# Latent attention: the mask added by VectorE on the way to SBUF, both heads normalised by GpSimd

## The chip, the cores and the metric

The program runs on one core of a Trainium2 chip. The metric is the device time of one launch in microseconds, as a median of several runs. A profiled execution of the same program gives the trace that is read below.

## The reference, cut to what matters

The program computes four blocks one after the other over `x` of shape (16, 128, 256). The change touches the third only, an attention with latent queries and keys, a banded mask and 16 heads:

```
kv_c = kv @ W_kvc;  q_c = q @ W_dq                      # latent width 64 and 96
q_nope = q_c @ W_uq;  q_rope = rope(q_c @ W_qr)         # 16 heads
k_nope = kv_c @ W_uk; v = kv_c @ W_uv; k_rope = rope(kv_c @ W_kr)
scores = (q_nope . k_nope + q_rope . k_rope) / sqrt(128 + 64)
good = (k_ids <= seg_id) & (k_ids >= seg_id - 8)
scores = where(good, scores, -1e30)
out = softmax(scores) @ v @ W_o
```

The mask depends on the batch row, the query and the key, and not on the head.

## The kernel before

The stage is `phase_latent_attention`. Sixteen batches are worked in four groups of `GROUP` = 4, and the 16 heads in 8 pairs, so the stage is 32 steps, here called pairs 0 to 31; `S = it * PAIRS + i` numbers them. One tile is 128 queries by 4 batches of 128 keys, 128x512 in f32. The first and the last group are written out, the two between run in a hardware loop (`Fori`). Every engine has its own program in written order, and semaphores tie them.

For pair S, TensorE (`pe_pass`) does in this order: the scores of both heads of S (`pe_scores`: four products a head, each of which shows as two passes in the trace, and then the mask, a product of the identity with `z.mask` that adds into the same bank), the transposition of head 0 of pair S-1 (`pe_turn`, h = 0), the rotated query part and the query of head 0 of pair S+2, the transposition of head 1 of S-1, the query of head 1 of S+2, the sixteen passes of values of S-1 (`pe_values`), and twelve products with the output weights for S-2 (`pe_out`). Both transpositions write one bank, `pT_ps`. So that of head 1 waits until ScalarE has copied head 0 out (`pT_out`):

```
            if h == 1:
                pe.wait_ge(pT_out, 2 * S + 1)
```

ScalarE (`act_pass`) does in this order: four exponentials of head 0 of S, one a batch, with the sums; the two copies of the transposed tiles of S-1 (`act_turn`); four exponentials of head 1 of S; the value copy of S-1. Since the order is fixed, the copy of head 0 comes only after the exponentials of head 0.

VectorE (`ve_pass`) takes the maxima of both heads out of the scores' banks (L1733), turns and scales the queries of S+2 (`ve_rot` L1686, `ve_cos` L1693), takes reciprocals of the sums (`ve_rec` L1704), normalises head 1 (`ve_norm_odd` L1708), and makes the low part of the values (`ve_values` L1712). Once in each group it also copies the group's values (L1718), adds the output of the group before to `X` (L1725), and in the last group it takes statistics (L744).

GpSimd (`pool_pass`) normalises head 0 (L1780) and then adds the rotated part to both queries of S+2 (`pool_sum`, L1773). `rot` is a single buffer: `ve_rot` of the next pair waits until both sums are done.

An earlier stage, the plain attention (tiles named b_), adds its mask on VectorE from PSUM to SBUF (L571), takes the maxima from SBUF (L575), and has its exponentials read and write SBUF (L522).

Of the kernel before, what the change touches and what calls it, by code (L numbers as in the profile page):

```python
# [5 lines left out]
F32 = mybir.dt.float32  # L6
# [3 lines left out]
ALU = mybir.AluOpType  # L10
ACT = mybir.ActivationFunctionType
X_AXIS = mybir.AxisListType.X
ds = bass.ds

P = 128
# [3 lines left out]
GROUP = 4  # L19
# [6 lines left out]
PAIRS = HEADS // 2  # L26
# [39 lines left out]
def over_groups(a):  # L66

    return a.unsqueeze(2).broadcast_to([P, GROUP, P])
# [1449 lines left out]
def phase_latent_attention(nc, e, z, qc_hi, qc_lo, fn):  # L1518
# [3 lines left out]
    AHEAD = 2  # L1522
    with ExitStack() as ctx:
        def sb(name, shape, dt=F32):
            return ctx.enter_context(nc.sbuf_tensor(f"t_{name}", shape, dt))

        def sem(name):
            return ctx.enter_context(nc.semaphore(f"t_{name}"))
# [3 lines left out]
        q = sb("q", [P, 2, 2, GW])  # L1532
        prob = sb("prob", [P, 2, 2, GROUP, P])
# [3 lines left out]
        nmax, sums, rec = (sb(n, [P, 2, 2, GROUP]) for n in ("nmax", "sums", "rec"))  # L1537
        bank = [ctx.enter_context(nc.psum_tensor(f"t_bank{i}", [P, GW], F32)) for i in range(8)]
        b_ps, a_ps, pT_ps, sc_ps, wo_ps = bank[0], bank[1:3], bank[3], bank[4:6], bank[6:8]
        c_ps = b_ps  # L1540

        rot_proj, rot_done, q_proj, cos_done, q_sum = (sem(n) for n in ("rot_proj", "rot_done", "q_proj", "cos_done", "q_sum"))
        scores_done, max_done, exp_done, rec_done, norm_even, norm_odd = (
            sem(n) for n in ("scores_done", "max_done", "exp_done", "rec_done", "norm_even", "norm_odd"))
        pT_done, pT_out, pv_done, c_hid, c_lod, wo_done, added, val_in = (
            sem(n) for n in ("pT_done", "pT_out", "pv_done", "c_hid", "c_lod", "wo_done", "added", "val_in"))

        def shifted(it, i, by, first, last):

            n = i + by  # L1550
            if n < 0:
                return None if first else (it - 1, n + PAIRS)
            if n >= PAIRS:
                return None if last else (it + 1, n - PAIRS)
            return it, n

        def known_before(it, i, n):

            return isinstance(it, int) and it * PAIRS + i < n
# [20 lines left out]
        def pe_scores(pe, it, i):  # L1580
            S = it * PAIRS + i
            for h in range(2):
                pe.wait_ge(q_sum, 2 * S + h + 1)
                if not known_before(it, i, 1):
                    pe.wait_ge(exp_done, GROUP * (2 * S - 1 + h))
                for b in range(GROUP):
                    c = slice(b * P, (b + 1) * P)
                    keys = (it * GROUP + b) * P
                    at = slice(keys, keys + P) if isinstance(it, int) else ds(keys, P)
                    pe.matmul(sc_ps[h][:, c], q[:, i % 2, h, c], z.key[:, h, at], start=(b == 0), stop=False,  # L1590
                              skip_group_check=True)
                pe.matmul(sc_ps[h][:].rearrange("p (b k) -> p b k", b=GROUP), e.ident_r[:],
                          z.mask[:, ds(it * GROUP, GROUP)], start=False, stop=True, skip_group_check=True)\
                    .then_inc(scores_done, 1)

        def pe_turn(pe, it, i, h):
            S = it * PAIRS + i
# [57 lines left out]
        def act_exp(act, it, i, h):  # L1655
            S = it * PAIRS + i
            act.wait_ge(max_done, 2 * S + h + 1)
            for b in range(GROUP):
                act.activation(prob[:, i % 2, h, b], sc_ps[h][:, b * P:(b + 1) * P], ACT.Exp, bias=nmax[:, i % 2, h, b:b + 1],  # L1659
                               accum_out=sums[:, i % 2, h, b:b + 1]).then_inc(exp_done, 1)  # L1660

        def act_turn(act, it, i, h):
# [18 lines left out]
        def ve_rot(ve, it, i):  # L1681
            S = it * PAIRS + i
            ve.wait_ge(rot_proj, S + 1)
            if not known_before(it, i, 1):
                ve.wait_ge(q_sum, 2 * S)
            ve.tensor_tensor(by_batch(rot[:]), by_batch(b_ps[:]), table(T_SIN_Q), ALU.mult).then_inc(rot_done, 1)  # L1686

        def ve_cos(ve, it, i, h):
            S = it * PAIRS + i
            ve.wait_ge(q_proj, 2 * S + h + 1)  # L1690
            if not known_before(it, i, AHEAD):
                ve.wait_ge(scores_done, 2 * (S - AHEAD) + h + 1)
            ve.tensor_tensor(by_batch(q[:, i % 2, h]), by_batch(a_ps[h][:]), table((T_EVEN, T_ODD)[h]), ALU.mult).then_inc(cos_done, 1)  # L1693
# [4 lines left out]
        def by_batch(a):  # L1698
            return a.rearrange("p (b c) -> p b c", b=GROUP)

        def ve_rec(ve, it, i, h):
            S = it * PAIRS + i
            ve.wait_ge(exp_done, GROUP * (2 * S + h + 1))
            ve.reciprocal(rec[:, i % 2, h], sums[:, i % 2, h]).then_inc(rec_done, 1)  # L1704

        def ve_norm_odd(ve, it, i):
            ve.wait_ge(rec_done, 2 * (it * PAIRS + i) + 2)
            ve.tensor_tensor(prob[:, i % 2, 1], prob[:, i % 2, 1], over_groups(rec[:, i % 2, 1]), ALU.mult).then_inc(norm_odd, 1)  # L1708

        def ve_values(ve, it, i):  # L1710
            ve.wait_ge(c_hid, it * PAIRS + i + 1)
            ve.tensor_tensor(c_lo[:, i % 2], c_ps[:], c_hi[:, i % 2].bitcast(F32), ALU.subtract).then_inc(c_lod, 1)  # L1712

        def ve_group_values(ve, it, first):

            if not first:
                ve.wait_ge(pv_done, it * PAIRS)
            ve.tensor_copy(val[:].rearrange("p b c -> p (b c)"),  # L1718
                           z.val[:, ds(it * GROUP, GROUP)].rearrange("p b c -> p (b c)")).then_inc(val_in, 1)
# [7 lines left out]
        def ve_pass(ve, it, first=False, last=False):  # L1727
            for i in range(PAIRS):
                S = it * PAIRS + i
                before, ahead = shifted(it, i, -1, first, last), shifted(it, i, AHEAD, first, last)  # L1730
                for h in range(2):
                    ve.wait_ge(scores_done, 2 * S + h + 1)
                    ve.tensor_reduce(nmax[:, i % 2, h], by_batch(sc_ps[h][:]), X_AXIS, ALU.max, negate=True).then_inc(max_done, 1)  # L1733
                if ahead:
                    ve_rot(ve, *ahead)
                    ve_cos(ve, *ahead, 0)
                ve_rec(ve, it, i, 0)
                if ahead:
                    ve_cos(ve, *ahead, 1)
                ve_rec(ve, it, i, 1)  # L1740
                ve_norm_odd(ve, it, i)
                if before:
                    ve_values(ve, *before)
                if i == 0:
                    ve_group_values(ve, it, first)
                if i == 1 and not first:
                    ve_add(ve, it - 1)
                if i >= 2 and last:
                    if i == 2:
                        ve.wait_ge(added, 2 * (GROUPS - 1))  # L1750
                    if i < 6:
                        done = early_statistics(ve, e.stats, e.X, i - 2, 4)
                    if i == 5:
                        fn.link(ve, done)
                    if i == 6:
                        fn.aggregate(ve, e.stats, range(EARLY))
                    if i == 7:
                        fn.invert(ve, slice(0, EARLY))

        def pool_sum(pool, it, i, h):  # L1760

            S = it * PAIRS + i
            rows = slice(KVC, P) if h == 0 else slice(0, ROPE)
            pool.wait_ge(rot_done, S + 1)
            pool.wait_ge(cos_done, 2 * S + h + 1)

            if h == 1:
                pool.wait_ge(q_sum, 2 * S + 1)
            elif not known_before(it, i, 1):
                pool.wait_ge(q_sum, 2 * S)  # L1770
                if not known_before(it, i, AHEAD):
                    pool.wait_ge(norm_even, S - AHEAD + 1)
            pool.tensor_tensor(q[rows, i % 2, h], q[rows, i % 2, h], rot[rows, :], ALU.add).then_inc(q_sum, 1)  # L1773

        def pool_pass(pool, it, first=False, last=False):
            for i in range(PAIRS):
                S = it * PAIRS + i
                ahead = shifted(it, i, AHEAD, first, last)
                pool.wait_ge(rec_done, 2 * S + 1)
                pool.tensor_tensor(prob[:, i % 2, 0], prob[:, i % 2, 0], over_groups(rec[:, i % 2, 0]), ALU.mult).then_inc(norm_even, 1)  # L1780
                if ahead:
                    pool_sum(pool, *ahead, 0)
                    pool_sum(pool, *ahead, 1)
# [740 lines left out]
```

## Time and profile before

| | us |
|---|---|
| median of 3 runs | 1614.22 |
| lowest and highest | 1611.99, 1614.25 |
| the profiled execution, its own time | 1615.21 |
| its span | 1613.4 |
| mean granted clock of TensorE, share of full | 0.963 |

The profile page gives TensorE 1484.7 us busy of the span (92%), VectorE 856.8, ScalarE 650.1 and GpSimd 638.8. Times below are in us from the start of the span; in the trace PE is TensorE's products, PEld its weight loads, DVE VectorE, ACT ScalarE, POOL GpSimd. Matmuls are pipelined, so a row's length is not its price: what counts is from one start to the next.

### The profile page before, as it was taken

The page shows a single profiled execution, that of the slowest core. Times are in us where ns is not written, and L with a number is a line of the kernel's source. Part 1 is how long each engine was busy: PE and PEld are TensorE (multiplying, and loading weights), DVE is VectorE, ACT ScalarE, POOL GpSimd, SP SyncE. Part 2 cuts the span into 40 slices and gives each one's busy share as a digit, 9 for nine tenths or more (in the row PEclk, how much of TensorE's full clock was granted, in tenths as well). Part 3 has the DMA queues.
Part 4 walks back from the last instruction along what each step waited for, and adds up shares of the span by engine and source line. Part 5 has one row for each costly group of instructions (what it writes and reads, how often), then busy time and mean ns, then how long its engine had stood idle before and what let it go on. Part 6 is the DMA issues. An engine that isn't in the chain of part 4 may idle for free. (4 is left out here: it accounts for less than half of the span.)

```text
span 1613.4 us, 25780 instructions
## 1 busy us (share of the span) xinstructions
PE 1484.7 (92%) x9484; PEld 1319.1 (82%) x9484; DVE 856.8 (53%) x1647; ACT 650.1 (40%) x1880; POOL 638.8 (40%) x498
## 2 busy tenths in 40 slices
PE   4399999999999986999999999968999999969997
PEld 4379999989999975888888888855898999858886
DVE  4733343434345765534334344456666667678885
ACT  2244544444444543322222222224455555544442
POOL 4123431231244530365454636332544444225553
PEclk9789999999999997999999999979999999989998
DMA  6020210000000003123231312141000000000000
GB/s 215 0 102 1 79 52 3 1 28 27 1 1 1 1 1 102 34 81 111 63 113 59 114 59 65 52 135 52 1 2 1 1 0 1 2 1 11 13 14 17
DMA packets 29974, 65.19 MB, mean 40 GB/s; under 512 B 4852, under 2 KB 11316, under 8 KB 28216
## 3 DMA queue, kind: packets, MB, share of 16 engines
q1 hardware_dynamic: 29032, 61.15, 11.7%
q10 hardware_dynamic: 848, 2.76, 0.5%
q8 instruction: 61, 1.00, 0.3%
q14 instruction: 33, 0.27, 0.1%
HBM read 61.66 MB, written 2.24 MB: 40 GB/s over the span
## 5 line engine op out<-in xcount | busy, mean ns | idle before, releaser
L1112 POOL TENSOR_TENSOR in_lo<-inner,in_hi 128x512 fp32r<-128x512 f32 x100 | 129.3, 1293 | 247.7 <-ACT in_hi L1054 247.7
L1087 DVE TENSOR_TENSOR gated<-m_bank,spread_cw 128x512 f32<-128x512 f32 x100 | 69.1, 691 | 216.8 <-ACT m_bank L1049 216.8
L1049 ACT ACTIVATE m_bank<-m_bank 128x512 f32<-128x512 f32 x100 | 58.1, 582 | 298.9 <-PE m_bank L829 298.8
L616 POOL TENSOR_TENSOR b_prob<-b_prob,b_rec 128x512 f32<-128x512 f32 x64 | 66.7, 1042 | 251.9 <-DVE b_rec L581 251.9
L827 PE MATMUL m_bank<-m_hT_hi,m_hi 128*128 128x512 f32 x400 | 160.9, 402 | 2.3 <-DVE gated L1087 2.3
L829 PE MATMUL m_bank<-m_hT_hi,m_lo 128*128 128x512 f32 x400 | 160.2, 401 | 0.0
L828 PE MATMUL m_bank<-m_hT_lo,m_hi 128*128 128x512 f32 x400 | 160.2, 400 | 0.0
L522 ACT ACTIVATE b_prob<-b_prob,b_nmax 128x128 f32<-128x128 f32 x256 | 99.3, 389 | 89.2 <-DVE b_nmax L575 89.2
L1659 ACT ACTIVATE t_prob<-t_bank,t_nmax 128x128 f32<-128x128 f32 x256 | 90.5, 369 | 90.7 <-DVE t_nmax L1733 90.7
L827 PE MATMUL b_ring<-hT_hi,w_hi 128*128 128x512 f32 x256 | 107.7, 421 | 5.3 <-DVE ao_lo L550 2.8
L827 PE MATMUL m_bank<-m_hi,in_hi 128*128 128x256 f32 x400 | 112.4, 281 | 0.0
L828 PE MATMUL m_bank<-m_lo,in_hi 128*128 128x256 f32 x400 | 111.6, 279 | 0.0
L829 PE MATMUL m_bank<-m_hi,in_lo 128*128 128x256 f32 x400 | 111.4, 279 | 0.0
L1773 POOL TENSOR_TENSOR t_q<-t_q,t_rot 64x512 f32<-64x512 f32 x64 | 88.7, 1387 | 44.2 <-DVE t_q L1693 37.7
L829 PE MATMUL b_ring<-hT_hi,w_lo 128*128 128x512 f32 x256 | 102.0, 399 | 0.0
L828 PE MATMUL b_ring<-hT_lo,w_hi 128*128 128x512 f32 x256 | 101.5, 397 | 0.0
L571 DVE TENSOR_TENSOR b_prob<-b_sc,causal 128x512 f32<-128x512 f32 x64 | 44.1, 691 | 102.7 <-PE b_sc L445 102.5
L544 DVE COPY v<-b_ring 128x512 f32<-128x512 f32 x64 | 44.3, 692 | 96.8 <-PE b_ring L829 96.8
L829 PEld LDWEIGHTS m_bank<-m_hT_hi,m_lo 128*128 128x128 f32 x400 | 76.4, 191 | 18.7
L827 PEld LDWEIGHTS m_bank<-m_hT_hi,m_hi 128*128 128x128 f32 x400 | 76.5, 191 | 17.0 <-DVE gated L1087 2.7
L1780 POOL TENSOR_TENSOR t_prob<-t_prob,t_rec 128x512 f32<-128x512 f32 x32 | 33.3, 1041 | 139.0 <-DVE t_rec L1704 139.0
L828 PEld LDWEIGHTS m_bank<-m_hT_lo,m_hi 128*128 128x128 f32 x400 | 76.4, 191 | 13.8
(314 smaller groups left out, 4392.7 us busy)
## 6 DMA issues: line engine op xcount, KB each, us to landing
spread_cw<-cw_rows SPq DMA_DIRECT2D x104, 128.0 KB, 2.9
m_raw<-in_w_moe SPq DMA_DIRECT2D x20, 384.0 KB, 3.7
w_raw<-in_w_attn SPq DMA_DIRECT2D x6, 1024.0 KB, 5.0
spread_cw<-cw_rows SPq DMA_DIRECT2D x16, 224.0 KB, 2.9
fw_raw<-in_w_ffn SPq DMA_DIRECT2D x1, 3072.0 KB, 10.1
spread_cw<-cw_rows SPq DMA_DIRECT2D x16, 192.0 KB, 2.8
spread_cw<-cw_rows SPq DMA_DIRECT2D x16, 160.0 KB, 2.8
X<-in_x SPq DMA_DIRECT2D x4, 512.0 KB, 12.1
```

Source lines behind the costliest of these rows:

```text
L522: act.activation(prob[:, h, b], prob[:, h, b], ACT.Exp, bias=nmax[:, j % 2, h, b:b + 1], accum_out=sums[:, j % 2, h, b:b + 1]).then_inc(ex ...
L544: ve.tensor_copy(v[:, j % 2, t:t + 2].rearrange("p t c -> p (t c)"), ring[u % RING][:]).then_inc(v_out, 1)
L571: ve.tensor_tensor(prob[:, h], sc_ps[h][:].rearrange("p (b m) -> p b m", b=GROUP), w.causal[:].unsqueeze(1).broadcast_to([P, GROUP, P]), A ...
L616: pool.tensor_tensor(prob[:, h], prob[:, h], over_groups(rec[:, j % 2, h]), ALU.mult).then_inc(norm_done, 1)
L827: pe.matmul(out, l_hi, r_hi, start=start, stop=False, skip_group_check=True)
L828: pe.matmul(out, l_hi, r_lo, start=False, stop=False, skip_group_check=True)
L829: return pe.matmul(out, l_lo, r_hi, start=False, stop=stop, skip_group_check=True)
L1049: act.activation(g_ps[i % 2][:], g_ps[i % 2][:], ACT.Silu).then_inc(silu_done, 1)
L1087: ve.tensor_tensor(gated[:, par], g_ps[par][:], spread_cw[:, j], ALU.mult).then_inc(gated_done, 1)
L1112: pool.tensor_tensor(in_lo[:, i % RING], inner[:, i % 2], in_hi[:, i % RING].bitcast(F32), ALU.subtract).then_inc(in_lod, 1)
L1659: act.activation(prob[:, i % 2, h, b], sc_ps[h][:, b * P:(b + 1) * P], ACT.Exp, bias=nmax[:, i % 2, h, b:b + 1], accum_out=sums[:, i % 2, ...
L1773: pool.tensor_tensor(q[rows, i % 2, h], q[rows, i % 2, h], rot[rows, :], ALU.add).then_inc(q_sum, 1)
```

## The change

The mask is no longer a product on TensorE. VectorE adds it while it moves the scores from PSUM into `prob` in SBUF, takes the maxima from there, and the exponentials work on `prob` in place. The bank of scores is then free once the add is done, not once the exponentials are. VectorE no longer normalises head 1; GpSimd does it, ahead of the two sums.

```diff
@@ pe_scores
-                    pe.wait_ge(exp_done, GROUP * (2 * S - 1 + h))
+                    pe.wait_ge(masked, 2 * S - 1 + h)
...
-                    pe.matmul(sc_ps[h][:, c], q[:, i % 2, h, c], z.key[:, h, at], start=(b == 0), stop=False,
-                              skip_group_check=True)
-                pe.matmul(sc_ps[h][:].rearrange("p (b k) -> p b k", b=GROUP), e.ident_r[:],
-                          z.mask[:, ds(it * GROUP, GROUP)], start=False, stop=True, skip_group_check=True)\
-                    .then_inc(scores_done, 1)
+                    mm = pe.matmul(sc_ps[h][:, c], q[:, i % 2, h, c], z.key[:, h, at], start=(b == 0), stop=(b == GROUP - 1),
+                                   skip_group_check=True)
+                mm.then_inc(scores_done, 1)
@@ act_exp
-                act.activation(prob[:, i % 2, h, b], sc_ps[h][:, b * P:(b + 1) * P], ACT.Exp, bias=nmax[:, i % 2, h, b:b + 1],
+                act.activation(prob[:, i % 2, h, b], prob[:, i % 2, h, b], ACT.Exp, bias=nmax[:, i % 2, h, b:b + 1],
@@ new
+        def ve_mask(ve, it, i, h):
+            S = it * PAIRS + i
+            ve.wait_ge(scores_done, 2 * S + h + 1)
+            if not known_before(it, i, 2):
+                ve.wait_ge(pT_done, 2 * (S - 2) + h + 1)
+            ve.tensor_tensor(prob[:, i % 2, h], by_batch(sc_ps[h][:]), z.mask[:, ds(it * GROUP, GROUP)].bitcast(F32),
+                             ALU.add).then_inc(masked, 1)
+            ve.wait_ge(masked, 2 * S + h + 1)
+            ve.tensor_reduce(nmax[:, i % 2, h], prob[:, i % 2, h], X_AXIS, ALU.max, negate=True).then_inc(max_done, 1)
@@ ve_pass
-                    ve.wait_ge(scores_done, 2 * S + h + 1)
-                    ve.tensor_reduce(nmax[:, i % 2, h], by_batch(sc_ps[h][:]), X_AXIS, ALU.max, negate=True).then_inc(max_done, 1)
+                    ve_mask(ve, it, i, h)
...
-                ve_norm_odd(ve, it, i)
@@ pool_sum
-                    pool.wait_ge(norm_even, S - AHEAD + 1)
+                    pool.wait_ge(norm_odd, S - AHEAD + 1)
@@ pool_pass
+                pool.wait_ge(rec_done, 2 * S + 2)
+                pool.tensor_tensor(prob[:, i % 2, 1], prob[:, i % 2, 1], over_groups(rec[:, i % 2, 1]), ALU.mult).then_inc(norm_odd, 1)
```

How the order moves is shown at three places. First TensorE at the end of pair 1 and the start of pair 2 (lines of before with -, of after with +; 1604 and 1602, 1621 and 1619 are the same line before and after):

```order
-L1604 MATMUL t_bank<-ident,t_prob 128x128 x4
-L827 MATMUL t_bank<-qc_hi,l_wa_hi 128x512
-L828 MATMUL t_bank<-qc_lo,l_wa_hi 128x512
-L829 MATMUL t_bank<-qc_hi,l_wa_lo 128x512
-L1621 MATMUL t_bank<-t_pT,t_val 128x128 x8
-L1590 MATMUL t_bank<-l_key,t_q 128x128 x4
-L1592 MATMUL t_bank<-l_mask,ident_r 128x512
-L1590 MATMUL t_bank<-l_key,t_q 128x128 x4
-L1592 MATMUL t_bank<-l_mask,ident_r 128x512
-L1604 MATMUL t_bank<-ident,t_prob 128x128 x4
```

```order
+L1602 MATMUL t_bank<-ident,t_prob 128x128 x4
+L827 MATMUL t_bank<-qc_hi,l_wa_hi 128x512
+L828 MATMUL t_bank<-qc_lo,l_wa_hi 128x512
+L829 MATMUL t_bank<-qc_hi,l_wa_lo 128x512
+L1619 MATMUL t_bank<-t_pT,t_val 128x128 x8
+L1590 MATMUL t_bank<-l_key,t_q 128x128 x8
+L1602 MATMUL t_bank<-ident,t_prob 128x128 x4
```

The two mask products are gone and nothing else has moved on TensorE. Next VectorE over one whole pair, before:

```order
L1733 TENSOR_REDUCE t_nmax<-t_bank 128x4 x2
L1686 TENSOR_TENSOR t_rot<-t_bank,l_tab 128x512
L1693 TENSOR_TENSOR t_q<-t_bank,l_tab 128x512
L1704 RECIPROCAL t_rec<-t_sums 128x4
L1693 TENSOR_TENSOR t_q<-t_bank,l_tab 128x512
L1704 RECIPROCAL t_rec<-t_sums 128x4
L1708 TENSOR_TENSOR t_prob<-t_prob,t_rec 128x512
L1712 TENSOR_TENSOR t_c_lo<-t_bank,t_c_hi 128x512
```

And after, for a pair of the first group:

```order
L1711 TENSOR_TENSOR t_prob<-t_bank,l_mask 128x512
L1714 TENSOR_REDUCE t_nmax<-t_prob 128x4
L1711 TENSOR_TENSOR t_prob<-t_bank,l_mask 128x512
L1714 TENSOR_REDUCE t_nmax<-t_prob 128x4
L1684 TENSOR_TENSOR t_rot<-t_bank,l_tab 128x512
L1691 TENSOR_TENSOR t_q<-t_bank,l_tab 128x512
L1702 RECIPROCAL t_rec<-t_sums 128x4
L1691 TENSOR_TENSOR t_q<-t_bank,l_tab 128x512
L1702 RECIPROCAL t_rec<-t_sums 128x4
L1718 TENSOR_TENSOR t_c_lo<-t_bank,t_c_hi 128x512
```

An add now stands ahead of each of the two maxima, and the normalisation of head 1 is gone. Last GpSimd over one pair, before and after:

```order
L1780 TENSOR_TENSOR t_prob<-t_prob,t_rec 128x512
L1773 TENSOR_TENSOR t_q<-t_q,t_rot 64x512 x2
```

```order
L1784 TENSOR_TENSOR t_prob<-t_prob,t_rec 128x512
L1786 TENSOR_TENSOR t_prob<-t_prob,t_rec 128x512
L1777 TENSOR_TENSOR t_q<-t_q,t_rot 64x512 x2
```

The second normalisation stands between the first and the sums, so the sums now come after the reciprocal of head 1.

## Rows read from the trace of the kernel before

**Rows 1.** Busy time by stretch, pairs 8 to 15: engines, PEclk, DMA share, GB/s.

```profile
1202.90:1271.20 68.30, 68.15 (x502) 61.92 (x501) 44.31 (x76) 36.74 (x152) 30.59 (x24) 1.00 0.01 1
```

**Rows 2.** TensorE's timeline: first scores of pair 2 and of pair 30.

```profile
1149.40 0.62 PE L1590 MATMUL t_bank<-l_key,t_q 128*128 128x128 f32 x4
...
1390.10 0.39 PE L1590 MATMUL t_bank<-l_key,t_q 128*128 128x128 f32 x2
```

**Rows 3.** TensorE's timeline through pair 9, and the start of pair 10.

```profile
1209.51 1.05 PE L1590 MATMUL t_bank<-l_key,t_q 128*128 x8
1210.32 0.47 PE L1592 MATMUL t_bank<-l_mask,ident_r 128*128 x1
1210.63 1.05 PE L1590 MATMUL t_bank<-l_key,t_q 128*128 x8
...
1213.12 0.40 PE L828 MATMUL t_bank<-qc_lo,l_wa_hi 96*128 x1
1213.36 0.40 PE L829 MATMUL t_bank<-qc_hi,l_wa_lo 96*128 x1
1213.70 0.63 PE L1604 MATMUL t_bank<-ident,t_prob 128*128 128x128 f32 x4
...
1218.09 0.50 PE L1590 MATMUL t_bank<-l_key,t_q 128*128 x3
```

**Rows 4.** VectorE and ScalarE in the same pair 9.

```profile
1210.83 0.69 DVE L1733 TENSOR_REDUCE t_nmax<-t_bank 128x4 f32<-128x512 f32 x1 [0.20 <-PE t_bank L1592]
1211.56 0.37 ACT L1659 ACTIVATE t_prob<-t_bank,t_nmax 128x128 f32<-128x128 f32 x1 [2.68 <-DVE t_nmax L1733]
1212.94 0.61 ACT L1664 ACTIVATE t_pT<-t_bank 128x512 f32<-128x512 f32 x1
```

**Rows 5.** The plain attention's mask add and maxima, by line: ns min/median/max.

```profile
L571 DVE TENSOR_TENSOR b_prob<-b_sc,causal x64: 673/692/693, 98.4 to 593.5; 128x512 f32<-128x512 f32 x64
L575 DVE TENSOR_REDUCE b_nmax<-b_prob x64: 674/676/678, 99.9 to 594.7; 128x4 f32<-128x512 f32 x64
```

**Rows 6.** ScalarE there: the first of eight exponentials, and what follows the eight.

```profile
303.40 0.40 ACT L522 ACTIVATE b_prob<-b_prob,b_nmax 128x128 f32<-128x128 f32 x1 [2.51 <-DVE b_nmax L575]
...
306.50 2.02 ACT L514 ACTIVATE qk<-b_ring 128x512 f32<-128x512 f32 x4
```

**Rows 7.** VectorE, an instruction and the next, which waits for its result.

```profile
1105.01 0.68 DVE L1397 TENSOR_TENSOR k_uqT<-k_bank,l_tab 128x512 f32<-128x512 f32 x1
1105.79 0.69 DVE L1400 TENSOR_TENSOR k_uqT<-k_uqT 128x512 f32<-128x512 f32 x1
```

**Rows 8.** By line: VectorE's normalisation of head 1, ns min/median/max.

```profile
L1708 DVE TENSOR_TENSOR t_prob<-t_prob,t_rec x32: 691/1078/1445, 1139.5 to 1405.3; 128x512 f32<-128x512 f32 x32
```

**Rows 9.** GpSimd's second sum and VectorE's group copy after pair 8.

```profile
1208.67 1.54 POOL L1773 TENSOR_TENSOR t_q<-t_q,t_rot 64x512 f32<-64x512 f32 x1
...
1209.60 1.03 DVE L1718 COPY t_val<-l_val 128x768 f32 x1
```

**Rows 10.** VectorE at the end of pair 9 and the start of pair 10.

```profile
1216.39 0.18 DVE L1704 RECIPROCAL t_rec<-t_sums 128x4 f32<-128x4 f32 x1 [0.63 <-ACT t_prob L1659]
...
1218.42 1.29 DVE L1725 TENSOR_TENSOR X<-t_bank,X 128x512 f32 x2
1219.63 0.68 DVE L1733 TENSOR_REDUCE t_nmax<-t_bank 128x4 f32<-128x512 f32 x1
```

**Rows 11.** GpSimd's normalisation over the stage: count, busy, mean ns, idle before it.

```profile
L1780 POOL TENSOR_TENSOR t_prob<-t_prob,t_rec 128x512 f32<-128x512 f32 x32 | 33.3, 1041 | 139.0 <-DVE t_rec L1704 139.0
```

**Rows 12.** Two stretches of the last stage, columns as in the first group.

```profile
1427.00:1440.00 13.00, 10.85 (x46) 8.14 (x46) 8.07 (x26) 5.35 (x9) 1.97 (x1) 1.00 0.00 0
1440.00:1460.00 20.00, 13.82 (x74) 11.44 (x73) 16.76 (x29) 6.47 (x12) 8.20 (x6) 0.83 0.00 1
```

**Rows 13.** The sixteen value passes of pair 0, behind an idle stretch of TensorE.

```profile
1144.84 0.63 PE L1604 MATMUL t_bank<-ident,t_prob 128*128 128x128 f32 x4 [2.79 <-ACT t_pT L1664]
...
1146.00 3.57 PE L1621 MATMUL t_bank<-t_pT,t_val 128*128 128x128 f32 x16
```

More of the change, by code:

```diff
@@ L1542, in phase_latent_attention @@
         rot_proj, rot_done, q_proj, cos_done, q_sum = (sem(n) for n in ("rot_proj", "rot_done", "q_proj", "cos_done", "q_sum"))
-        scores_done, max_done, exp_done, rec_done, norm_even, norm_odd = (
-            sem(n) for n in ("scores_done", "max_done", "exp_done", "rec_done", "norm_even", "norm_odd"))
+        scores_done, masked, max_done, exp_done, rec_done, norm_even, norm_odd = (
+            sem(n) for n in ("scores_done", "masked", "max_done", "exp_done", "rec_done", "norm_even", "norm_odd"))
         pT_done, pT_out, pv_done, c_hid, c_lod, wo_done, added, val_in = (
@@ L1704, in ve_rec @@
             ve.reciprocal(rec[:, i % 2, h], sums[:, i % 2, h]).then_inc(rec_done, 1)
-        def ve_norm_odd(ve, it, i):
-            ve.wait_ge(rec_done, 2 * (it * PAIRS + i) + 2)
-            ve.tensor_tensor(prob[:, i % 2, 1], prob[:, i % 2, 1], over_groups(rec[:, i % 2, 1]), ALU.mult).then_inc(norm_odd, 1)
+        def ve_mask(ve, it, i, h):
[7 more added lines that the diff above has]
+            ve.tensor_reduce(nmax[:, i % 2, h], prob[:, i % 2, h], X_AXIS, ALU.max, negate=True).then_inc(max_done, 1)
         def ve_values(ve, it, i):
```

## The prediction

> **What bounds the kernel now.** I read the busy time by stretch first. In the stretch that holds pairs 8 to 15, TensorE is busy 68.15 of 68.30 us at full clock [rows 1], and by that alone the stage looks bound by TensorE, so that work taken off it would be time won. The timeline of one pair says something narrower. Let T be the start of a pair's first score pass. In pair 9 T is 1209.51 and the next pair starts at 1218.09, so a pair takes 8.58 [rows 3]; from pair 2 to pair 30 it is (1390.10 - 1149.40) / 28 = 8.60 [rows 2].
>
> Now follow, in the same pair, what the transposition of head 1 (of the pair before) waits for. The scores of head 0 with their mask product end at 1210.32 + 0.47 = 1210.79 [rows 3]. VectorE's maxima start 0.04 later, at 1210.83, and ScalarE's first exponential at 1211.56, 0.73 after that. Four exponentials take until 1212.94, which is 1.38. Then ScalarE copies the transposed tile of head 0 in 0.61, until 1213.55 [rows 4]. TensorE's transposition of head 1 starts at 1213.70, 0.15 behind the copy. TensorE itself would have been ready a little earlier: the last query product starts at 1213.36 and its like before it took 0.24 from start to start, which gives 1213.60 [rows 3]. So TensorE idles 0.10 there, and the chain from scores over maxima, exponentials and copy back to TensorE is already the longer of two nearly equal ways. It takes 4.19 from T, and everything TensorE has behind the transposition, 4.39, follows in a row. The 8.58 is their sum. The chain that sets the time is thus TensorE, VectorE, ScalarE, TensorE in every pair, with next to no slack.
>
> **The change part by part, pairs 2 to 31.** These are 30 pairs; each has the transposition of head 1 behind the exponentials of head 0 of its own turn.
>
> *The mask products.* From the first pass of head 0 to that of head 1 are 1.12, and eight passes that span 1.05 with the last one's 0.275 of length in it are spaced (1.05 - 0.275) / 7 = 0.11, so eight take 0.89 [rows 3]. A mask product costs TensorE 0.23, two of them 0.47 a pair, 15.0 for 32 pairs. Both lie ahead of the transposition of head 1, where TensorE waits anyway; its part of the gain is a longer wait. On the chain the removal is worth more directly: the scores of head 0 end at T + 1.05 in place of T + 1.28, a gain of 0.23.
>
> *The add.* It is not in this stage's trace; the plain attention has the same operation, PSUM plus a table in SBUF to SBUF, at 0.692 [rows 5]. The maxima behind it wait for its result. Such a pair of VectorE instructions starts 0.78 apart [rows 7]. Bounds: 0.69 if there were no gap, 0.78 with this one. I take 0.78.
>
> *The maxima* read SBUF in place of PSUM: 0.676 [rows 5] against 0.69 [rows 4], a gain of 0.015. The Trainium skill, "VectorE: DVE Perf Modes", section on the TRN2 errata, gives VectorE a fixed cost of 120 cycles from PSUM and 58 from SBUF; by that an instruction from SBUF would be some 0.065 shorter, and my sum 1.5 us less. The two rows differ by 0.015 only, and I go by them.
>
> *The exponentials* read SBUF in place of PSUM. The plain attention's eight start at 303.40 and what follows starts at 306.50, so they are 0.3875 apart and four take 1.55 [rows 6], against 1.38 now: plus 0.17. The bound from below is no difference, plus 0.
>
> Sum on the chain: - 0.23 + 0.78 - 0.015 + 0.17 = 0.70 a pair. Bounds: - 0.23 + 0.69 - 0.015 + 0 = 0.45 and 0.70 itself. The period becomes 8.58 + 0.70 = 9.28. TensorE, ready at T + 4.09 - 0.47 = T + 3.62, waits until T + 4.89, so 1.27 a pair against 0.10 now. Thirty pairs give + 21.0, bounds + 13.5 and + 21.0.
>
> *The normalisation of head 1.* It leaves VectorE (1.08, [rows 8]) and costs GpSimd 1.04 more [rows 11]. I cost it at nothing, for what covers it: its tile is wanted by the transposition in the next pair at T' + 4.89, T' being that pair's start. The reciprocal of head 1 starts at T + 6.88 now [rows 10], and 0.87 later after the change (0.70 and the longer exponentials of head 1, 0.17), at T + 7.75. GpSimd normalises some 0.25 later, until T + 9.05 = T' - 0.23: 5.1 of slack. Behind it on GpSimd stand the two sums, at most 1.54 each [rows 9], until T + 12.2 = T' + 2.9; next late would be the rotated query part, which reuses `rot` and which VectorE, after two adds and two maxima from T' + 1.09, reaches at about T' + 3.8. That leaves 0.9. Without that cover, each 0.1 too late would only eat into VectorE's own slack before its values, not into TensorE's wait at T + 4.89. The removal from VectorE buys nothing either: VectorE waits for TensorE at the start of nearly every pair.
>
> *VectorE's extra work between pairs.* The add must start at T + 1.09, where the maxima now start at T + 1.32, so what VectorE does in between has 0.23 less room. After pair 9 it adds to `X` from 1218.42 and the maxima start at 1219.63, which is 1.54 after 1218.09, so 0.22 late already [rows 3, 10]. After the change they come 0.45 late, 0.23 more, in three groups: + 0.7. The group copy ends at 1210.63, 0.42 behind the end of GpSimd's sum at 1208.67 + 1.54 = 1210.21, although it began at 1209.60 [rows 9]: it waits for GpSimd. After the change GpSimd's first sum would end near T' + 1.1, the copy near T' + 1.5, and the add start 0.3 late, in three groups: + 1.0, bounds 0 and + 2.5. Pairs 0 and 1, where the pipeline fills, I take at nothing, bounds - 0.5 and + 0.7.
>
> Sum: 21.0 + 0.7 + 1.0 = + 22.7. The profiled execution took 1615.2, so 1637.9; it stands 1.0 above the median of the runs, so 1636.9, and I say 1637.
>
> **The rivals.**
>
> *TensorE is the bound and the add is hidden.* For it speaks the busy share [rows 1]. It would give 0.47 a pair, 1614.2 - 15 = 1599. Against it: TensorE's wait of 0.10 in each pair. It decides only where the chain does not grow, and there the add would have to cost under 0.08, with exponentials from SBUF at their dearer price, against 0.69 on every row. Chance 5%.
>
> *The chain grows less.* Add and maxima overlap, or exponentials from SBUF cost no more: + 13.5 to + 18, 1628 to 1632. Against it stand 64 instructions of each kind in the plain attention [rows 5, 6]. It is the low part of my forecast's own range, 10%.
>
> *GpSimd holds VectorE up.* The normalisation of head 1 takes 0.69 at its fastest and 1.08 in the median, with GpSimd at work beside it [rows 8]. After the change GpSimd's sums run beside the add and the maxima of head 0. If each of the two, or one of them, lost 0.39, it would be 30 x 0.39 = + 12 or more, 1649. Against it: the slow one reads two tiles in SBUF, while add and maxima read one each. Chance 6%.
>
> *TensorE's clock falls.* Its stall grows from 0.10 to 1.27 in 9.28, so it would be busy 86%. Behind a wait of 2.8 the sixteen value passes of pair 0 took 3.57 [rows 13], where 16 x 0.11 = 1.8 is usual, a loss of 1.8. In the last stage a stretch with TensorE busy 10.85 of 13.00 kept the full clock, and one with 13.82 of 20.00 had 0.83 [rows 12]; 86% lies above the one that kept it. Once a group the fall costs 4 x 1.8 = + 7, 1644; once a pair + 54, 1691. The Trainium skill, "TensorE: Matmul & The Clock Gate", section on a second failure mode, tells of a kernel whose TensorE idles briefly and often and whose clock goes back and forth; that is this rival. Chance 7%.
>
> **How the numbers follow.** My forecast with its low part has 80%, the fast rival 5%, GpSimd's hold 6%, the clock 7%, and 2% are left to a gain and a loss that meet. The range reaches down to the lower bound of the chain, 1614.2 + 13.5 = 1628, and up past the group copy's bound (1638.5) to the clock rival's cheap case, 1644. A measurement of this kernel can tell a change of 0.2%, about 3 us. Faster 6%, the same 3%, slower 91%.
>
> **What the changed profile would show.** A pair takes 9.28 and not 8.58; ScalarE's first exponential starts at T + 2.6 (now T + 2.05); the transposition of head 1 waits 1.27 for ScalarE's copy and stands among the waits with some 38 us in all; the exponentials are 0.3875 apart; GpSimd's second normalisation has no one waiting for it. I am wrong if the period falls towards 8.0, if the maxima or the add last 1.0 or more beside GpSimd, or if the granted clock of the stage is under 1.

## The result and the profile after

The changed kernel took 1637.9 us in the median of 4 runs (1637.0 to 1640.1), against 1613.1 for the kernel before beside it (1610.9 to 1614.3). The ratio is 1.016, with a 95% interval of 1.0141 to 1.0178, so it is slower by 25 us. The forecast was 1637, range 1628 to 1644. The profiled execution took 1640.1, with a span of 1638.3 and a mean clock of 0.959.

The first two views are the busy times of the whole span and of the stretch that holds about pairs 8 to 15 (engines, PEclk, DMA share, GB/s), which answers to [rows 1].

```profile
PE 1476.0 (90%) x9420; PEld 1313.2 (80%) x9420; DVE 860.9 (53%) x1679; ACT 658.2 (40%) x1880; POOL 664.5 (41%) x530
...
1206.00:1280.00 74.00, 64.68 (x486) 59.07 (x485) 46.51 (x83) 38.86 (x152) 36.55 (x33) 1.00 0.01 1
```

TensorE lost 64 mask products, but also its full load: 64.68 of 74.00 us, 87%, where it had 68.15 of 68.30. Its clock stayed full. The longest wait of TensorE's products in the stage says what it now waits for (us in total, times, longest).

```profile
PE t_bank L1602 <- ACT t_pT L1662: 39.2, 31, 2.5
```

L1602 is the transposition (L1604 before), L1662 ScalarE's copy of a transposed tile. This wait was 5.6 us in 3 places before. Now an ordinary pair, number 12, on the three engines of the chain; it answers to [rows 3, 4].

```profile
1242.62 1.95 PE L1590 MATMUL t_bank<-l_key,t_q 128*128 x16
...
1246.00 0.39 PE L829 MATMUL t_bank<-qc_hi,l_wa_lo 96*128 x1
1247.44 0.63 PE L1602 MATMUL t_bank<-ident,t_prob 128*128 128x128 f32 x4 [1.05 <-ACT t_pT L1662]
...
1251.83 0.61 PE L1590 MATMUL t_bank<-l_key,t_q 128*128 x4
```

```profile
1243.72 0.69 DVE L1711 TENSOR_TENSOR t_prob<-t_bank,l_mask 128x512 f32<-128x512 f32 x1 [1.00 <-PE t_bank L1590]
1244.44 0.69 DVE L1714 TENSOR_REDUCE t_nmax<-t_prob 128x4 f32<-128x512 f32 x1
```

```profile
1245.16 0.40 ACT L1657 ACTIVATE t_prob<-t_prob,t_nmax 128x128 f32<-128x128 f32 x1 [3.17 <-DVE t_nmax L1714]
...
1246.72 0.57 ACT L1662 ACTIVATE t_pT<-t_bank 128x512 f32<-128x512 f32 x1
```

With T = 1242.62 the add starts at T + 1.10, the maxima 0.72 later, the exponentials 0.72 later, the copy 1.56 later, and the transposition of head 1 0.72 behind the copy's start, at T + 4.82. Before it stood at T + 4.19 [rows 3]. What follows takes 1251.83 - 1247.44 = 4.39, as before. The pair takes 9.20 in place of 8.58. The last query product starts at 1246.00, so that TensorE was ready at 1246.23 and idled 1.2.

From pair 2 to pair 30 the stage answers to [rows 2] as follows; the last two rows are the starts of pair 30 and of pair 31.

```profile
1149.36 0.61 PE L1590 MATMUL t_bank<-l_key,t_q 128*128 128x128 f32 x4
...
1409.83 0.39 PE L1590 MATMUL t_bank<-l_key,t_q 128*128 128x128 f32 x2
...
1420.02 0.39 PE L1590 MATMUL t_bank<-l_key,t_q 128*128 128x128 f32 x2
```

That is 260.5 us in 28 pairs, 9.30 each, against 240.7 and 8.60: 19.8 of the 24.9 us by which the span grew. The rest, from the same traces: pairs 0 and 1 take 2.5 less (13.45 against 15.92), pair 30 takes 2.2 more (10.19 against 8.00), pair 31 to the last product of the stage 2.2 more (16.86 against 14.68), and what follows the stage 0.8 more. The code ahead of the stage took 2.4 more. It is the same code, and reached pair 0 at 1135.91 against 1133.48; in the traces of all eleven kernels, which share it, that start lies between 1132.6 and 1135.9. So these 2.4 are scatter and not a cost of the change.

### The profile page after: what moved, and what is told of

It is laid out like the page before. It is cut to its first block and busy times, and to the rows that moved or that the text cites. A ratio compares the mean times of both kernels' runs of the same rounds, so it can differ in the third digit from the quotient of the medians.

```text
span 1638.3 us, 25778 instructions
## 1 busy us (share of the span) xinstructions
PE 1476.0 (90%) x9420; PEld 1313.2 (80%) x9420; DVE 860.9 (53%) x1679; ACT 658.2 (40%) x1880; POOL 664.5 (41%) x530
## 3 DMA queue, kind: packets, MB, share of 16 engines
q1 hardware_dynamic: 29032, 61.15, 11.5%
## 5 line engine op out<-in xcount | busy, mean ns | idle before, releaser
L1657 ACT ACTIVATE t_prob<-t_prob,t_nmax 128x128 f32<-128x128 f32 x256 | 99.2, 390 | 106.5 <-DVE t_nmax L1714 106.5
L1777 POOL TENSOR_TENSOR t_q<-t_q,t_rot 64x512 f32<-64x512 f32 x64 | 81.7, 1276 | 44.0 <-DVE t_q L1691 34.3
L827 PE MATMUL b_wo<-w_hi,ao_hi 128*128 128x256 f32 x256 | 75.8, 296 | 4.6 <-DVE ao_lo L550 4.6
## 6 DMA issues: line engine op xcount, KB each, us to landing
fw_raw<-in_w_ffn SPq DMA_DIRECT2D x1, 3072.0 KB, 10.1
```

What stands on the lines that cost most here:

```text
L827: pe.matmul(out, l_hi, r_hi, start=start, stop=False, skip_group_check=True)
L1657: act.activation(prob[:, i % 2, h, b], prob[:, i % 2, h, b], ACT.Exp, bias=nmax[:, i % 2, h, b:b + 1], accum_out=sums[:, i % 2, h, b:b + 1 ...
```

## The experiments

Each was timed against the kernel before on the same chip. Ratios are to the kernel before, with 95% intervals.

| kernel | median us | ratio |
|---|---|---|
| changed | 1637.9 | 1.0160 (1.0141 to 1.0178) |
| e1_add_only | 1650.5 | 1.0227 (1.0205 to 1.0249) |
| e2_norm_only | 1613.0 | 0.9986 (0.9971 to 1.0000) |
| e3_copy_first | 1595.6 | 0.9879 (0.9861 to 0.9897) |
| e4_copy_first_before | 1605.6 | 0.9941 (0.9926 to 0.9957) |
| e5_no_mask | 1606.3 | 0.9943 (0.9928 to 0.9959) |
| e6_add_in_psum | 1630.3 | 1.0099 (1.0078 to 1.0120) |
| e7_both_adds_first | 1669.3 | 1.0335 (1.0311 to 1.0360) |
| e8_add_only_copy_first | 1600.6 | 0.9928 (0.9902 to 0.9954) |
| e9_psum_copy_first | 1595.6 | 0.9907 (0.9882 to 0.9932) |

The kernel before took 1613.1 beside the changed kernel, 1614.3 beside e1 to e4, 1615.4 beside e5 to e7, and 1612.8 beside e8 and e9. Times of different groups therefore compare only to within about 2 us; the ratios do not have this flaw.

### The chain, without touching the work: e3 and e4

My theory was that TensorE, VectorE, ScalarE and TensorE form a chain that ends in ScalarE's copy of head 0, and that this copy is late only by its place behind four exponentials. e3 is the changed kernel with two lines exchanged:

```diff
@@ act_pass
-                act_exp(act, it, i, 0)
                 if before:
                     act_turn(act, *before, 0)
+                act_exp(act, it, i, 0)
+                if before:
                     act_turn(act, *before, 1)
```

> The changed kernel, but ScalarE copies the transposed head 0 of the pair before ahead of the exponentials of head 0, not behind them. Nothing is taken away; the copy only no longer waits for the chain. Theory: TensorE's wait of some 1.2 us a pair goes, TensorE's own work bounds the pair at about 8.0 us, 1593 to 1598. Rival (the add costs because VectorE has more to do, or the stall sits elsewhere): the time stays at 1630 or above. Rival (clock): the same, with less than full clock in the stage.

It took 1595.6, 42 us less than the changed kernel and less than the kernel before (ratio 0.988). TensorE and ScalarE in an ordinary pair of it:

```profile
1230.53 1.95 PE L1590 MATMUL t_bank<-l_key,t_q 128*128 x16
...
1234.14 0.60 PE L1602 MATMUL t_bank<-ident,t_prob 128*128 128x128 f32 x4
...
1238.50 0.72 PE L1590 MATMUL t_bank<-l_key,t_q 128*128 x5
```

```profile
1232.96 0.60 ACT L1662 ACTIVATE t_pT<-t_bank 128x512 f32<-128x512 f32 x1 [3.06 <-PE t_bank L1602]
1233.45 0.39 ACT L1657 ACTIVATE t_prob<-t_prob,t_nmax 128x128 f32<-128x128 f32 x1
```

The copy now stands at T + 2.43, the transposition of head 1 at T + 3.61 with no wait, and the pair takes 7.97. The stretch with these pairs shows TensorE without a gap at full clock:

```profile
1206.00:1270.00 64.00, 63.99 (x488) 59.65 (x487) 45.50 (x84) 38.24 (x152) 36.84 (x32) 1.00 0.01 1
```

No instruction was removed. So in these pairs the add does not cost by its work on VectorE, and the clock, full here and in the changed kernel, is not what the change lost.

e4 makes the same exchange in the kernel before.

> The same exchange in the kernel before. Theory: only the 0.1 us a pair that TensorE waits there is won, some 3 us, 1609 to 1612. Rival (the exchange is worth much by itself, whatever the mask does): 1600 or below.

It took 1605.6, ratio 0.994, about 9 us less, three times what I expected. Its two first scores, of pair 9 and pair 10:

```profile
1204.35 1.06 PE L1590 MATMUL t_bank<-l_key,t_q 128*128 x8
...
1212.79 0.27 PE L1590 MATMUL t_bank<-l_key,t_q 128*128 x1
```

A pair takes 8.44, and so does every one from 2 to 29. The kernel before has 8.60 on average, so 28 x 0.16 = 4.4 come from there: the 0.10 to 0.14 of each pair and the lateness of VectorE's extra work behind pairs 9, 17 and 25, which no longer reaches TensorE. Another 3.7 come from pair 1, which takes 7.9 in place of 11.6. There the copy of head 0 had been very late (the wait of 2.79 in [rows 13]), and the value passes behind the wait had been slow: they take 2.02 here in place of 3.57, so 1.6 of the 3.7 are the clock. I had left pair 1 out. The difference 8.44 - 7.97 = 0.47 between e4 and e3 is the price of the two mask products where TensorE is the bound, as the prediction read it from their spacing.

### The two parts apart: e1 and e2

e1 is the add with head 1 still normalised on VectorE.

```diff
@@ ve_pass, the changed kernel
                 ve_rec(ve, it, i, 1)
+                ve_norm_odd(ve, it, i)
@@ pool_pass
-                pool.wait_ge(rec_done, 2 * S + 2)
-                pool.tensor_tensor(prob[:, i % 2, 1], prob[:, i % 2, 1], over_groups(rec[:, i % 2, 1]), ALU.mult).then_inc(norm_odd, 1)
@@ pool_sum
-                    pool.wait_ge(norm_odd, S - AHEAD + 1)
+                    pool.wait_ge(norm_even, S - AHEAD + 1)
```

> The changed kernel with the normalisation of head 1 back on VectorE: the mask's part of the change alone. Theory (the chain scores, add, maxima, exponentials, copy, transposition of head 1 sets the pair): a pair still takes about 9.20 us, and the time is that of the whole change, 1635 to 1639. Rival (GpSimd's second normalisation costs something, by holding up the sums or VectorE): the time falls well below, 1620 to 1630.

It took 1650.5, 13 us more than the whole change (11 by the ratios); neither theory had that. e2 is the other part, the reverse edit in the kernel before.

```diff
@@ ve_pass, the kernel before
-                ve_norm_odd(ve, it, i)
@@ pool_pass
+                pool.wait_ge(rec_done, 2 * S + 2)
+                pool.tensor_tensor(prob[:, i % 2, 1], prob[:, i % 2, 1], over_groups(rec[:, i % 2, 1]), ALU.mult).then_inc(norm_odd, 1)
@@ pool_sum
-                    pool.wait_ge(norm_even, S - AHEAD + 1)
+                    pool.wait_ge(norm_odd, S - AHEAD + 1)
```

> The kernel before with head 1 normalised by GpSimd, the mask still a product: the other part alone. Theory: nothing waits for it, 1613 to 1615. Rival (GpSimd's part of the change costs): several us more, 1618 or above.

It took 1613.0, ratio 0.9986 (0.9971 to 1.0000): nothing that can be told from no change. An ordinary pair takes 8.57. So the move alone is worth about nothing, and with the add it is worth 13 us. VectorE's timeline of e1 shows why; the first rows are an ordinary pair, the last ones a pair in which VectorE also takes statistics.

```profile
1245.05 1.78 DVE L1706 TENSOR_TENSOR t_prob<-t_prob,t_rec 128x512 f32<-128x512 f32 x1
1246.75 0.68 DVE L1722 TENSOR_TENSOR t_c_lo<-t_bank,t_c_hi 128x512 fp32r<-128x512 f32 x1
1247.48 0.69 DVE L1715 TENSOR_TENSOR t_prob<-t_bank,l_mask 128x512 f32<-128x512 f32 x1
...
1386.06 1.81 DVE L1706 TENSOR_TENSOR t_prob<-t_prob,t_rec 128x512 f32<-128x512 f32 x1
1387.79 0.68 DVE L1722 TENSOR_TENSOR t_c_lo<-t_bank,t_c_hi 128x512 fp32r<-128x512 f32 x1
1388.39 1.06 DVE L744 BATCH_NORM_STATS2 stats<-X 128x6 f32<-128x256 f32 x3
1389.37 0.67 DVE L1715 TENSOR_TENSOR t_prob<-t_bank,l_mask 128x512 f32<-128x512 f32 x1
```

The normalisation lasts 1.8, because GpSimd's second sum starts just ahead of it, at 1244.99, and runs until 1246.28; the normalisation ends 0.55 behind that sum (the rows are in the last section). In the ordinary pair the add still comes at T + 1.09 (T = 1246.39 in the same trace), with no room left, and the pair takes 9.20 as in the changed kernel. Where anything more stands on VectorE the add is late: here it starts at T + 1.97, T being this row of TensorE:

```profile
1387.40 0.39 PE L1590 MATMUL t_bank<-l_key,t_q 128*128 128x128 f32 x2
```

The four pairs with statistics then take 10.3, 10.0, 10.1 and 10.1 against 9.5, 9.2, 9.2 and 9.2 in the changed kernel: 3.4 us. Pair 1 takes 3.6 more, pairs 10 and 18 (behind the addition to `X`) 2.2 and 0.6, and pair 30 2.1. The sum is 11.9, by which the stage of e1 is longer from the start of pair 0 to that of pair 31 (296.0 against 284.1). A part of it comes with long value passes, so with the clock: they take 2.39 in pair 1, 2.81 in pair 10 and 3.62 in pair 30, where 1.95 is usual (3.43 in pair 30 of the changed kernel).

e8 asks the same once TensorE doesn't wait for the chain: e1 with the exchange of e3.

> The add alone (head 1 normalised by VectorE), with ScalarE's copy of head 0 ahead of the exponentials. It asks whether the move of the normalisation matters once TensorE no longer waits for the chain. VectorE then has two adds, two maxima, three table products, a normalisation that lasts up to 1.8 us beside GpSimd's sums, and the values, near 7.5 us in a pair of 8.0. Theory (the normalisation costs where VectorE's room runs out): above the version with both parts, which took 1595.6, by 2 to 15 us, 1598 to 1611. Rival (the normalisation costs nothing once the chain is off the path): 1594 to 1597.

It took 1600.6, ratio 0.9928 (0.9902 to 0.9954), 5 us above e3, and the two intervals lie just apart (e3 ends at 0.9897, e8 begins at 0.9902). The times alone are weak evidence, for e9 below, which has both parts too, has an interval that overlaps with that of e8. The traces say more: from pair 0 to pair 31 e8 takes 252.9 and e3 247.0. Ordinary pairs take 7.97 in both, and 4.9 of the 5.9 lie in pairs 9, 10, 17, 18 and 25 to 29, where more stands on VectorE. That is in the range of the theory: the move of the normalisation is worth some 5 us there and 13 us where TensorE waits for the chain.

### The size of the terms: e5, e6, e7

e5 leaves out the mask and adds nothing, so its output is not the reference's: the reductions and exponentials are those of the kernel before.

```diff
@@ pe_scores, the kernel before
-                    pe.matmul(sc_ps[h][:, c], q[:, i % 2, h, c], z.key[:, h, at], start=(b == 0), stop=False,
-                              skip_group_check=True)
-                pe.matmul(sc_ps[h][:].rearrange("p (b k) -> p b k", b=GROUP), e.ident_r[:],
-                          z.mask[:, ds(it * GROUP, GROUP)], start=False, stop=True, skip_group_check=True)\
-                    .then_inc(scores_done, 1)
+                    mm = pe.matmul(sc_ps[h][:, c], q[:, i % 2, h, c], z.key[:, h, at], start=(b == 0), stop=(b == GROUP - 1),
+                                   skip_group_check=True)
+                mm.then_inc(scores_done, 1)
```

> The kernel before without any mask (neither product nor add; everything else as before). It prices the product. Theory of the chain: only the 0.23 us of head 0's product lie on it, 30 x 0.23 = 7 us less, 1605 to 1608. Rival (TensorE's work is the bound): both products count, 32 x 0.47 = 15 us less, 1597 to 1600.

It took 1606.3, 9 us less, and an ordinary pair 8.35: 0.23 less, the share of head 0's product alone. That speaks for the chain and against TensorE's work as the bound. The second product's 0.24 went into a longer wait: the transposition of head 1 starts 0.58 behind the last query product, where it was 0.34 before.

e6 adds in PSUM, in place.

```diff
@@ the changed kernel
-            ve.tensor_tensor(prob[:, i % 2, h], by_batch(sc_ps[h][:]), z.mask[:, ds(it * GROUP, GROUP)].bitcast(F32),
+            ve.tensor_tensor(by_batch(sc_ps[h][:]), by_batch(sc_ps[h][:]), z.mask[:, ds(it * GROUP, GROUP)].bitcast(F32),
-            ve.tensor_reduce(nmax[:, i % 2, h], prob[:, i % 2, h], X_AXIS, ALU.max, negate=True).then_inc(max_done, 1)
+            ve.tensor_reduce(nmax[:, i % 2, h], by_batch(sc_ps[h][:]), X_AXIS, ALU.max, negate=True).then_inc(max_done, 1)
-                act.activation(prob[:, i % 2, h, b], prob[:, i % 2, h, b], ACT.Exp, bias=nmax[:, i % 2, h, b:b + 1],
+                act.activation(prob[:, i % 2, h, b], sc_ps[h][:, b * P:(b + 1) * P], ACT.Exp, bias=nmax[:, i % 2, h, b:b + 1],
```

The scores' bank is again free only after the exponentials, as before the change.

> The changed kernel, but the add writes back into its PSUM bank, and maxima and exponentials read PSUM as before the change. It prices the exponentials' source. Theory: four exponentials take 1.38 in place of 1.55 us on the chain, 30 x 0.17 = 5 us less than the changed kernel, 1631 to 1635, if the add into PSUM lasts as long. Rival (the source doesn't matter, the length of ScalarE's instructions is off the path): 1637 to 1639.

It took 1630.3, 0.6 points of ratio under the changed kernel. ScalarE in one pair of it:

```profile
1241.64 0.37 ACT L1657 ACTIVATE t_prob<-t_bank,t_nmax 128x128 f32<-128x128 f32 x1 [3.19 <-DVE t_nmax L1712]
...
1243.03 0.61 ACT L1662 ACTIVATE t_pT<-t_bank 128x512 f32<-128x512 f32 x1
```

Four exponentials take 1.39 in place of 1.56, and an ordinary pair 9.08 in place of 9.20. The 0.17 were right; the copy behind them is 0.04 longer again. From pair 2 to pair 30 this gives 28 x 0.14 = 4.0 us, somewhat less than the 5 expected, and the time is just under the range. The span of the profiled execution is 8.5 us shorter: 2.1 of the rest lie ahead of the stage, where the code is the same, and 2.3 behind the start of pair 31, 1.5 of them in its value passes (2.01 in place of 3.49).

e9 is e6 with the exchange of e3.

> The version that adds in PSUM, with ScalarE's copy of head 0 ahead of the exponentials. Theory (TensorE's own work now bounds a pair at 7.97 us, and the exponentials' source is off the path): as the version that adds into SBUF, 1594 to 1597. Rival (shorter exponentials still count, or the bank held until the exponentials are done makes TensorE wait): away from it by 3 us or more, either way.

It took 1595.6, as e3 did to the tenth (that the last digit agrees is luck, as the ratios 0.9907 and 0.9879 show), and an ordinary pair 7.97. With the chain off the path the 0.17 is worth nothing.

e7 keeps the work of the changed kernel and does both adds ahead of both maxima.

```diff
@@ ve_pass, the changed kernel (ve_mask now ends with the add, ve_max is its reduction)
                 for h in range(2):
                     ve_mask(ve, it, i, h)
+                for h in range(2):
+                    ve_max(ve, it, i, h)
```

> The changed kernel, but VectorE does both adds ahead of both maxima. The work is the same; only the maxima of head 0 come some 0.8 us later, behind the add of head 1, which waits for its scores. Theory: each 0.1 us on the chain is paid in each pair, so 30 x 0.8 = 24 us more, 1658 to 1664. Rival (VectorE's amount of work counts, not its order): 1636 to 1640, or less, since no maxima then wait for the add just ahead of them.

It took 1669.3, 31 us above the changed kernel (28 by the ratios) and above the range of 1658 to 1664. An ordinary pair takes 9.96, 0.76 more, so 23 us in thirty pairs where 24 were expected. The surplus is the clock: of pairs 2 to 29 six take 11.5 to 11.9, which is 1.5 to 1.9 more than the others and 9.9 in all. The value passes of an ordinary pair and of one of these:

```profile
1178.61 1.95 PE L1619 MATMUL t_bank<-t_pT,t_val 128*128 128x128 f32 x16
```

```profile
1167.80 2.79 PE L1619 MATMUL t_bank<-t_pT,t_val 128*128 128x128 f32 x16
```

A stretch with such pairs has a granted clock of 0.93, with TensorE busy 82%:

```profile
1150.00:1200.00 50.00, 40.94 (x282) 37.28 (x281) 26.14 (x48) 23.53 (x94) 20.67 (x18) 0.93 0.00 1
```

## Why the prediction was right, and where it was not

**The bound was read rightly.** The sentence that carried it was that TensorE, although busy 68.15 of 68.30, waits 0.10 at one transposition. e5 (0.23 a pair and not 0.47), e3 (the stall gone by an exchange) and e7 (each 0.1 on the chain paid in every pair) show it from three sides. The rival in which TensorE is the bound and the add is hidden is refuted by the same runs.

**The chain's sum was 0.70 and measured 0.62 to 0.63.** The earlier end of the scores was right (- 0.22). The maxima start 0.72 behind the add and not 0.78; this was the term that was mis-sized most. The row that it came from has a second instruction that reads two tiles in SBUF, but no run shows that this makes the difference. Maxima to exponentials took 0.72 (0.715 forecast), and the exponentials 1.56 (1.55). The copy was 0.57 and not 0.61.

**The normalisation was costed wrongly.** "The removal from VectorE buys nothing either" failed. By itself it does buy nothing (e2), but beside the add it is worth 13 us (e1). I set the 1.08 of the kernel before against VectorE's waits of the kernel before, and did not ask what stood on VectorE after both parts: with the add, and with the normalisation drawn out to 1.8 beside GpSimd, there is no room left, and all extra work becomes late. What I had read as the normalisation's own length, 1.08, was set by the GpSimd sum that it met (last section). On GpSimd's side the step held: no one waited for the second normalisation except its own queue. The total came out near because the change has both parts.

**VectorE's work between pairs.** Forecast were + 1.7 in six pairs. The three pairs behind the group copy and the three behind the addition to `X` measure 9.51, 9.63, 9.51, 9.63, 9.59 and 9.50, so 2.2 above ordinary pairs; in the kernel before the like surplus was 0.5. This is + 1.7. What the forecast did not have is 0.2 more in each of pairs 8 and 16, the first of a loop turn, below, and 0.3 more in pair 2 (9.53; in the kernel before it had 0.1 more than an ordinary pair).

**Pairs 0 and 1 were to give nothing, bounds - 0.5 and + 0.7.** They gave - 2.5, outside of the bounds. Pair 0 takes 3.87 in place of 4.33: nothing in it waits for the chain, so there both mask products count in full, as they do in e5 (3.85). Pair 1 is 2.0 shorter, and 1.6 of this is the clock. Its value passes took 3.57 in the kernel before [rows 13], in a stretch with a granted clock of 0.51; in the changed kernel they took 1.95. The first row is of the kernel before, the second of the changed one.

```profile
1146.00:1149.50 3.50, 3.50 (x18) 3.50 (x17) 2.31 (x3) 1.50 (x9) 2.47 (x2) 0.51 0.00 0
```

```profile
1147.57 1.95 PE L1619 MATMUL t_bank<-t_pT,t_val 128*128 128x128 f32 x16
```

TensorE's wait ahead of them was 2.79 before and is 1.95 now; what kept the clock full this time is not shown. The other 0.4 lie ahead of the transposition of head 1. VectorE's group copy there takes 0.78 in place of the 1.64 before, and no normalisation stands ahead of it. e2 has this gain too (pair 1 takes 8.9 in place of 11.6, its value passes 2.02).

**The clock rival came true at two places.** The ordinary pairs, with TensorE busy 87%, kept the full clock, as forecast. But in pairs 30 and 31, which have no queries to work on, TensorE waits 2.5 where it waited 1.4 before, and the value passes behind the wait run slow. The last row is the stretch that holds both, with a granted clock of 0.76.

```profile
1414.70 0.82 PE L1602 MATMUL t_bank<-ident,t_prob 128*128 128x128 f32 x4 [2.49 <-ACT t_pT L1662]
1415.31 3.43 PE L1619 MATMUL t_bank<-t_pT,t_val 128*128 128x128 f32 x16
...
1425.44 3.49 PE L1619 MATMUL t_bank<-t_pT,t_val 128*128 128x128 f32 x16
```

```profile
1415.00:1429.00 14.00, 11.52 (x74) 11.31 (x72) 4.69 (x20) 7.02 (x29) 3.39 (x4) 0.76 0.01 2
```

They take 3.43 and 3.49 where the same passes took 2.01 before, so 1.4 and 1.5 of the 2.2 that each of the two pairs lost. That is 2.9 in all, in two pairs, where the rival's cheap case had 7, once in each group. The Trainium skill, "TensorE: Matmul & The Clock Gate", section on a second failure mode, tells of a kernel whose TensorE idles briefly and often and whose clock goes back and forth: the trace of e7 agrees with it, and that of the changed kernel in these two pairs only.

**The GpSimd rival did not come.** Adds took 0.68 to 0.69 and maxima 0.69 in each of 64 instances, although GpSimd's sums ran beside many of them.

That the forecast of 1637 came within 1 us is luck, for its errors cancelled. The chain was 2 us too dear over thirty pairs, and pairs 0 and 1 were 2.5 too dear. Against this the clock in pairs 30 and 31 (2.9) was left out, as were the surpluses of pairs 2, 8 and 16 (0.7) and the 3.2 outside of the stage, in code that the change does not touch.

## What to carry to other kernels

A busy share of 99.8% does not say that an engine is the bound; look for the one wait of 0.1 us in a pair, and ask what comes ahead of it. Work moved off that engine onto the chain that ends in the wait costs its full length each time, while the gain turns into a longer wait. Before moving work, look at the order on the engine in the middle: here two exchanged lines on ScalarE were worth 9 us to the kernel before and 42 to the changed one, and only with them is the change worth making (1595.6 against 1605.6).

## What was not expected of the hardware

A VectorE product of two SBUF tiles took 0.69 alone. When it started while a GpSimd instruction was running, it ended 0.55 behind the end of that instruction, and its length follows from this. In pair 9 of the kernel before, GpSimd's first sum ended at 1217.13 and the normalisation at 1217.69, so it lasted 1.08:

```profile
1215.86 1.27 POOL L1773 TENSOR_TENSOR t_q<-t_q,t_rot 64x512 f32<-64x512 f32 x1 [0.17 <-DVE t_q L1693]
```

```profile
1216.61 1.08 DVE L1708 TENSOR_TENSOR t_prob<-t_prob,t_rec 128x512 f32<-128x512 f32 x1
```

In e1 it started at 1245.05, just behind the start of a sum, which ended at 1246.28; it ended at 1246.83, and so lasted 1.78:

```profile
1244.99 1.29 POOL L1782 TENSOR_TENSOR t_q<-t_q,t_rot 64x512 f32<-64x512 f32 x1
```

This holds to 0.01 in all 30 places of the kernel before and in all 28 of e1 where the product started under a GpSimd instruction. In two places of e1 the product started first. It then took 0.69, with a sum beside it, and the sum took longer than its 1.27, in the first of the two 1.60:

```profile
1281.87 0.69 DVE L1706 TENSOR_TENSOR t_prob<-t_prob,t_rec 128x512 f32<-128x512 f32 x1
```

```profile
1282.11 1.60 POOL L1782 TENSOR_TENSOR t_q<-t_q,t_rot 64x512 f32<-64x512 f32 x1 [0.44 <-POOL t_q L1782]
```

The Trainium skill, "SBUF — State Buffer", section on the two sides of SBUF, says that a VectorE instruction with two SBUF inputs and a GpSimd instruction that reads SBUF lock each other out. The trace agrees in that the one that started second is drawn out, and in that the add, with one input in PSUM, is not.

In the first pair of a turn of the hardware loop the add starts late. Pair 8 starts at 1204.89; some of its passes and its add are these rows:

```profile
1205.56 1.28 PE L1590 MATMUL t_bank<-l_key,t_q 128*128 x10
...
1206.24 0.69 DVE L1711 TENSOR_TENSOR t_prob<-t_bank,l_mask 128x512 f32<-128x512 f32 x1 [1.26 <-PE t_bank L1590]
```

That is T + 1.35 in place of T + 1.10, and the pair takes 9.39. The scores of head 0 ended at 1205.95, so the add started 0.29 behind them, where in pair 12 it was 0.04. The trace has one register instruction of 0.08 with the add's own line ahead of the add in each of these two pairs and in no other; another of 0.06, with the line of the wait for the tile `prob`, stands before it. I take this to be the address of the mask's tile, which is worked out from the loop's counter, but no run here separates it.
